# Inverse roots of the norms: from step chains on VectorE to a power on GpSimd

**Profile.** The page is one execution under the profiler, slowest core; times in us unless marked ns, Lnnn a source line. Parts: engine busy times, 40 slices in busy tenths (PEclk is TensorE's granted clock), DMA queues, the critical chain, the costliest instruction groups (busy, mean ns, idle before and its releaser), DMA issues. The chain is left out here.

```text
span 1304.5 us, 16893 instructions
## 1 busy us (share of the span) xinstructions
PE 1140.0 (87%) x6091; PEld 803.6 (62%) x6091; DVE 844.8 (65%) x1637; ACT 662.7 (51%) x1205; POOL 429.4 (33%) x422
## 2 busy tenths in 40 slices
PE   4999999769999999989676786877799997699999
PEld 3666666447777588768553444555578883288644
DVE  5665665438887547623578998427775537657796
ACT  2555555447777521270464875456365525721263
POOL 0677677656553000070521000424045524100000
PEclk9999999879999999899798898889899998999999
DMA  4334334161010036300305000010211103016201
GB/s 139 101 112 144 106 113 142 37 215 31 28 30 1 5 140 227 108 22 1 114 1 202 1 1 1 1 33 2 66 33 51 47 1 130 1 65 217 106 1 65
DMA packets 37985, 92.62 MB, mean 71 GB/s; under 512 B 3598, under 2 KB 18254, under 8 KB 32846
## 3 DMA queue, kind: packets, MB, share of 16 engines
q1 hardware_dynamic: 37902, 91.55, 20.2%
HBM read 83.14 MB, written 8.39 MB: 70 GB/s over the span
## 5 line engine op out<-in xcount | busy, mean ns | idle before, releaser
L589 POOL TENSOR_TENSOR roped<-roped,turned 128x512 f32<-128x512 f32 x96 | 126.7, 1341 | 87.6 <-DVE turned L553 82.8
L1141 POOL MEMSET BIG<- 128x4096 f32 x8 | 27.8, 3512 | 199.8 <-DVE HN L206 199.8
L789 ACT ACTIVATE probs<-PS,nmax 128x257 f32<-128x257 f32 x128 | 59.0, 474 | 28.0 <-DVE nmax L830 28.0
L537 DVE TENSOR_TENSOR qh_low<-PS,qh 128x512 fp32r<-128x512 f32 x32 | 22.1, 691 | 74.7 <-ACT qh L469 74.7
L553 DVE TENSOR_TENSOR roped<-PS,rope_q_sb 128x512 f32<-128x512 f32 x96 | 64.2, 681 | 3.2 <-PE PS L139 3.2
L738 PE MATMUL PS<-kT,BIG 128*128 128x257 f32 x256 | 64.6, 398 | 1.8 <-POOL kT L698 1.2
L137 PE MATMUL PS<-wa_HT,wa_wqk 128*128 128x512 f32 x160 | 63.2, 395 | 2.1 <-DVE wa_HT_low L252 1.6
L830 DVE TENSOR_REDUCE nmax<-PS 128x1 f32<-128x257 f32 x128 | 47.0, 413 | 26.0 <-PE PS L738 25.7
L139 PE MATMUL PS<-wa_HT,wa_wqk_low 128*128 128x512 f32 x160 | 62.8, 392 | 0.0
L138 PE MATMUL PS<-wa_HT_low,wa_wqk 128*128 128x512 f32 x160 | 62.8, 392 | 0.0
L763 PE MATMUL PS<-pT,kr 128*128 128x512 f32 x128 | 60.3, 593 | 0.0
(11 more groups left out here) (303 smaller groups left out, 3271.3 us busy)
## 6 DMA issues: line engine op xcount, KB each, us to landing
piece<-in_ffw SPq DMA_DIRECT2D x16, 1024.0 KB, 5.2
wo<-in_ffw SPq DMA_DIRECT2D x8, 1024.0 KB, 6.5
wa_wo<-in_ffw SPq DMA_DIRECT2D x8, 1024.0 KB, 5.3
f_w<-ternary SPq DMA_DIRECT2D x3, 2048.0 KB, 10.8
wa_raw<-in_wqk SPq DMA_DIRECT2D x20, 256.0 KB, 2.7
wq_raw<-in_wq SPq DMA_DIRECT2D x16, 256.0 KB, 5.3
kv<-in_ctx SPq DMA_DIRECT2D x32, 128.0 KB, 2.1
wo<-in_wo SPq DMA_DIRECT2D x1, 4096.0 KB, 17.0
```

Of the source, the lines that this page charges most:

```text
L589: return pool.tensor_tensor(kept, kept, turned[:, m, half(j)], ALU.add)
L789: act.activation(probs[:, b % 2, g, 0:L], PS[:, g, 0:L], ACT.Exp, bias=nmax[:, b % 2, g:g + 1], accum_out=rsum[:, b % 2, g:g + 1]).then_in ...
```

**Timings so far.**

| what | value |
|---|---|
| time, median of 3 runs | 1306.9 us (1302.89 to 1311.31) |
| profiled execution: time, span | 1306.29 us, 1304.5 us |
| busy: TensorE, VectorE, ScalarE, GpSimd | 1140.0, 844.8, 662.7, 429.4 us |
| mean granted TensorE clock | 0.952 of full |
| first feed-forward with inner norm | about 692 to 808 us |
| centring, scaling and maximum, 8 passes of each | 18.7, 18.8, 18.3 us |

**Reference program.**

```python
def _layernorm(x, axis=-1, eps=1e-05):
    m = jnp.mean(x, axis=axis, keepdims=True)
    v = jnp.var(x, axis=axis, keepdims=True)
    return (x - m) / jnp.sqrt(v + eps)
...
    # the first feed-forward
    h = bitlinear(x, w1, b1)
    h = jax.nn.gelu(h, approximate=False)
    h = layernorm(h, gamma, beta)
    return bitlinear(h, w2, b2)
...
    x = x + _L0_xattn_ref(_layernorm(x, axis=-1), ctx_512, ...)
    x = x + _L0_attn_ref(_layernorm(x, axis=-1), ...)
    x = x + _L0_ffn_ref(_layernorm(x, axis=-1), ...)
    x = x + _L1_xattn_ref(_layernorm(x, axis=-1), ctx_512, ...)
    x = x + _L1_attn_ref(_layernorm(x, axis=-1), ...)
    x = x + _L1_ffn_ref(_layernorm(x, axis=-1), ...)
```

**Modification.** VectorE's two kinds of root chain go. For each tile, GpSimd adds EPS to the variance and raises it to the power -0.5, two instructions on one column of 128; VectorE waits for that tile's root before it uses it. The calls are put into GpSimd's programs: at the start of the first block, in a new GpSimd program of the wide output stages, into the steps of the narrow attention, and into the feed-forward's rounds behind the bias add.

```diff
-        def ln_roots(dve, use, lo, hi):
-            c = Chain(dve, ln_dve, ln_count[0])
-            v = veps[:, lo:hi]
-            dve.wait_ge(ln_agg, use * NT + hi)
-            c.step(dve.tensor_scalar(v, meanvar[:, lo:hi, 1], EPS, None, ALU.add))
-            c.join()
-            newton_root(c, v, rstd[:, lo:hi], rough[:, lo:hi])
-            ln_count[0] = c.n
+        def ln_root(pool, use, t):
+            n, one = use * NT + t, slice(t, t + 1)
+            pool.wait_ge(ln_agg, n + 1)
+            pool.tensor_scalar(veps[:, one], meanvar[:, t, 1:2], 1.0, EPS, ALU.mult, ALU.add).then_inc(ln_eps, 1)
+            pool.wait_ge(ln_eps, n + 1)
+            pool.tensor_tensor(rstd[:, one], veps[:, one], minus_half[:, :], ALU.pow).then_inc(ln_rooted, 1)
...
             if n >= AHEAD:
                 dve.wait_ge(ln_turn, n - AHEAD + 1)
+            dve.wait_ge(ln_rooted, n + 1)
             norm = dve.tensor_scalar(rows, X[:, t, :], meanvar[:, t, 0:1], rstd[:, t:t + 1], ALU.subtract, ALU.mult)
...
         def ln_early(dve, use, quantise=None):
-            ln_roots(dve, use, 0, early_roots[use])
             for t in range(early_rows[use]):
                 ln_rows(dve, use, t, quantise)
...
                 for t in range(NT):
                     tile_stats(dve, 0, t, x_in[t // 2], 16)
-                ln_roots(dve, 0, 0, NT)
...
-                if use and t == early_roots[use]:
-                    ln_roots(dve, use, t, NT)
                 ln_rows(dve, use, t, quantise)
...
                 def _(pool):
+                    pool.memset(minus_half[:, :], -0.5).then_inc(power_set, 1)
+                    pool.wait_ge(power_set, 1)
+                    for t in range(NT):
+                        ln_root(pool, 0, t)
                     pool.wait_ge(const_in, 32)
...
+                @block.gpsimd
+                def _(pool):
+                    for t in range(NT):
+                        ln_root(pool, use, t)
...
-                    in_steps((3, shift), (2, norm))
+                    in_steps((3, shift), (2, norm), (-2, lambda t: ln_root(pool, use + 1, t)))
...
+                    def hidden_root(t):
+                        one = slice(t, t + 1)
+                        pool.wait_ge(square_done, t + 1)
+                        pool.tensor_scalar(hvar[:, one], hsq[:, one], 1.0 / F, EPS, ALU.mult, ALU.add
+                                           ).then_inc(var_done, 1)
+                        pool.wait_ge(var_done, t + 1)
+                        pool.tensor_tensor(root[:, one], hvar[:, one], minus_half[:, :], ALU.pow
+                                           ).then_inc(root_done, 1)
+
+                    for i in ROUNDS:
+                        if tile_in(i):
+                            add_b2(i)
+                        if tile_in(i - 1):
+                            hidden_root(i - 1)
+                        if tile_in(i - 3):
+                            ln_root(pool, use + 1, i - 3)
...
                     def normed(t):
                         one = slice(t, t + 1)
                         c.join()
+                        dve.wait_ge(root_done, t + 1)
...
-                        if i == 0:
-                            ln_roots(dve, use, early_roots[use], NT)
                         if tile_in(i - 3):
                             residual(i - 3)
                         if tile_in(i - 1):
-                            inverse_root(i - 1)
                             centre(i - 1)
```

More of the change, by code:

```diff
@@ L100, in build @@
         negm = sb("negm", [P, 1])
+        minus_half = sb("minus_half", [P, 1])
         masks = sb("masks", [P, 3, S])
@@ L104, in build @@
         veps = sb("veps", [P, NT])
-        rough = sb("rough", [P, NT])
         rstd = sb("rstd", [P, NT])
@@ L128, in build @@
         abs_done = lasting_sem("abs_done")
+        ln_eps, ln_rooted = lasting_sem("ln_eps"), lasting_sem("ln_rooted")
+        power_set = lasting_sem("power_set")
         def split_product(pe, psum, pairs):
@@ L171, in tile_stats @@
             dve.bn_aggr(meanvar[:, t, :], stats[:, t, :]).then_inc(ln_agg, 1)
-        def newton_root(c, v, y, a):
-            dve = c.eng
-            c.step(dve.tensor_scalar(a.bitcast(I32), v.bitcast(I32), 1, None, ALU.logical_shift_right))
-            c.join()
[L179 to L189, removed]
-        def ln_roots(dve, use, lo, hi):
-            c = Chain(dve, ln_dve, ln_count[0])
-            v = veps[:, lo:hi]
-            dve.wait_ge(ln_agg, use * NT + hi)
-            c.step(dve.tensor_scalar(v, meanvar[:, lo:hi, 1], EPS, None, ALU.add))
-            c.join()
-            newton_root(c, v, rstd[:, lo:hi], rough[:, lo:hi])
-            ln_count[0] = c.n
+        def ln_root(pool, use, t):
[4 more added lines that the diff above has]
+            pool.tensor_tensor(rstd[:, one], veps[:, one], minus_half[:, :], ALU.pow).then_inc(ln_rooted, 1)
         def ln_rows(dve, use, t, quantise=None):
@@ L214, in ln_rows @@
             ln_count[0] = c.n
-        early_roots = (0, 7, 6, 7, 6, 7)
         early_rows = (0, 3, 0, 3, 3, 2)
         def ln_early(dve, use, quantise=None):
-            ln_roots(dve, use, 0, early_roots[use])
             for t in range(early_rows[use]):
@@ L1989, in biased_feed_forward @@
                 root = sb(name + "_root", [P, NT], stack=stack)
-                rough = sb(name + "_rough", [P, NT], stack=stack)
                 hmax = sb(name + "_hmax", [P, NT], stack=stack)
@@ L2008, in biased_feed_forward @@
                 square_done = sem(name + "_square")
+                var_done, root_done = sem(name + "_var"), sem(name + "_root_done")
                 h_scaled = sem(name + "_h_scaled")
@@ L2068, in _, with add_b2 @@
                     pool.wait_ge(b2_in, 16)
-                    for t in range(NT):
+                    def add_b2(t):
                         pool.wait_ge(x_scaled, t + 1)
                         pool.tensor_tensor(X[:, t, :], X[:, t, :], b2[:, :], ALU.add).then_inc(bias_done, 1)
+                    def hidden_root(t):
[13 more added lines that the diff above has]
+                            ln_root(pool, use + 1, i - 3)
                 @block.tensor
@@ L2254, in mean @@
                                           ALU.add, ALU.mult).then_inc(mean_done, 1)
[L2256 to L2274, removed]
                     def centre(t):
```

**Forecast.** VectorE was taken to set the feed-forward's pace, with ScalarE close behind. Savings of 13 us there, 2.6 us at the start and 2 us at other norms made about 18 us off 1306.9: 1289 us, range 1280 to 1299.

**After the run.** The edit saved 0.93% of the run time.

The changed kernel took 1294.88 us, the median of 6 runs (1292.49 to 1298.18), against 1307.99 us for the kernel before in 6 runs. The ratio is 0.9907, with a 95% interval of 0.9889 to 0.9926, so 0.9% faster; the two medians differ by 13.1 us. The forecast was 1289 us, with a range of 1280 to 1299 and most of the chance on a gain of over 1%, which the ratio just missed.

A forecast was written before the change was run, and what follows sets the result against it.

The forecast's parts named there:

- VectorE sets the pace in the feed-forward: Feed-forward with the inner norm: VectorE busy 14.28 of 15 us, against 12.29 for TensorE and 11.67 for ScalarE.
- GpSimd's root does not take the chain's place on the path: Feed-forward: squares ready at 743.21, root first read past 751.3; GpSimd otherwise has one bias add of 1.28 us per round.
- the pair: GpSimd's add and power for the inner norm's root, estimated at 1 to 2 us with their waits.
- I count 13 us of the 15.6: Feed-forward: eight rounds each lose a 1.95 us chain, at most 15.6 us; 13 counted because ScalarE is close.
- ScalarE's work as a sum per round: Feed-forward: 10.6 us of ScalarE work per 13.57 us round, plus waits for TensorE; 11.6 us rounds perhaps not reached everywhere.
- 2.6 us at the start and 2 us at the other norms: First norm's chain, 11.36 to 13.99, saves 2.6 us; chains at other norms, mostly beside matmuls, save 2 us together.
- The way to a slower kernel that I named: Inner norm's add and power taking 10 us: rounds lose 3.8 us, gain 1.95, about 1319 us; over 1% slower: 0.06.

**Why the prediction was right in its direction and too high in its size.**

The forecast was about 18 us off: 13 of 15.6 us in the feed-forward, 2.6 us at the first norm, 2 us at the others. The medians differ by 13.1 us.

**The main cause: VectorE sets the pace of the first feed-forward, and four of the eight chains taken from it were on the path.** The whole change has the ratio 0.9907 (0.9889 to 0.9926). With only the inner norm's root on GpSimd the kernel took 1298.61 us (0.9932, 0.9915 to 0.9948). With only four of the eight inner roots there, those of tiles 3, 4, 5 and 7, it took 1295.2 us (0.9916, 0.9895 to 0.9938), which cannot be told from the full change. With only the layer norms' roots moved it was slower, 1310.1 us (1.0024, 1.0011 to 1.0036). Four chains of 1.95 us are 7.8 us; the measured share, 0.84% or 11.0 us with an interval of 8 to 14, lies at or above that. The traces show it without the noise of the other stages: from the first rows to the last residual the feed-forward took 122.5 us in the kernel before, 114.8 us with these four chains gone, 111.8 us with all eight gone, and 113.9 us with the whole change. So in these traces the four are worth 7.7 us, and the other four at most 3.0 us more.

**"VectorE sets the pace in the feed-forward" was right.** In two of the middle rounds the centring passes moved from 13.57 to 11.62 us apart, the chain's whole 1.95 us.

**"GpSimd's root does not take the chain's place on the path" was right.** The squares are ready at 743.47, the root at 744.55, and it is read at 749.92. A kernel that left the inner norm's power out was no faster (ratio 0.9920, 0.9905 to 0.9935). I had given the pair 1 to 2 us; it came out at the lower end, 0.19 and 0.55 us when nothing is in its way, about 1 us with the wait between them.

**The step that failed: "I count 13 us of the 15.6", the eight chains' 1.95 us each, for the feed-forward.** Between its first rows and its last residual the trace shows 113.9 us against 122.5, so 8.6 us. I had allowed for ScalarE's work as a sum per round, and it did hold in the middle. What I had not looked at were the first and last rounds, where VectorE has less of its own to do between two maxima. There it waits for a loop through ScalarE's program. The timeline after, in such a round:

```profile
719.66 0.15 DVE L2225 TENSOR_SCALAR f_hscale<-f_hinv 128x1 f32<-128x1 f32 x1
719.73 2.34 DVE L2266 SCALAR_TENSOR_TENSOR BIG<-BIG,f_nmean,f_gamma 128x2048 f32<-128x2048 f32 x1
719.85 2.09 ACT L2185 ACTIVATE BIG<-BIG,f_magic,f_hscale 128x2048 f32<-128x2048 f32 x1 [2.83 <-DVE f_hscale L2225]
721.85 0.80 ACT L2157 ACTIVATE HN<-HN,f_magic,xscale 128x512 f32<-128x512 f32 x1
722.55 1.09 ACT L2174 ACTIVATE BIG<-PS,xdeq 128x1024 f32<-128x1024 f32 x1
...
723.64 1.10 ACT L2174 ACTIVATE BIG<-PS,xdeq 128x1024 f32<-128x1024 f32 x1
...
724.86 0.21 DVE L2259 TENSOR_SCALAR f_nmean<-f_hsum 128x1 f32<-128x1 f32 x1 [2.79 <-ACT BIG L2174]
```

VectorE's row scale at 719.66 releases the rounding of tile 0; only behind that stands the GELU of tile 2 in ScalarE's program, and VectorE's next mean needs that GELU. From the end of the row scale to the mean are 5.05 us. It has one centring pass of 2.34 us to put there. Before, the chain of 1.95 us stood there too, for nothing; the distance was the same 5.05 us (718.80 to 723.85):

```profile
718.65 0.15 DVE L2220 TENSOR_SCALAR f_hscale<-f_hinv 128x1 f32<-128x1 f32 x1
...
723.85 0.21 DVE L2253 TENSOR_SCALAR f_nmean<-f_hsum 128x1 f32<-128x1 f32 x1 [0.82 <-ACT BIG L2169]
```

In the middle rounds a row norm, a residual and the statistics fill that gap, and the chain came on top. So the chains of tiles 0, 1, 2 and 6 were mostly waiting time already: put back on VectorE, they lengthened the trace from first rows to last centring pass by 1.4 us, out of 7.8 (to the last residual by 3.0 us), and VectorE's waits for the GELU fell from 9.4 to 2.1 us.

My first attempt at naming the free tiles, from the distances between centring passes, was wrong by one tile. With the chain back for tiles 1, 2, 3 and 7 the time rose to 1303.81 us, 8.9 us over the full change. That is not four chains' worth either: two of them met GpSimd's bias add and took 3.0 us each, and 1.7 us were lost where no chain stood.

**"2.6 us at the start and 2 us at the other norms" failed as well, and came to about nothing.** The first rows did come 2.8 us earlier (11.18 against 13.99). It was given back at the ends of stages. A stage ends when every engine has finished its part, and GpSimd now roots the last tile there, after its statistics; before, VectorE left the last one or two tiles' chain to the next stage. At the start of the feed-forward after the change:

```profile
692.37 0.18 DVE L173 BATCH_NORM_AGGREGATE meanvar<-stats 128x2 f32<-128x6 f32 x1
...
692.91 0.55 POOL L180 TENSOR_TENSOR rstd<-veps,minus_half 128x1 f32<-128x1 f32 x1
...
693.88 0.55 DVE L2234 TENSOR_SCALAR HN<-X,meanvar,rstd 128x512 f32<-128x512 f32 x1 [1.33 <-PEq L1272]
```

The first row follows the last statistics by 1.33 us, and by 0.33 us in the kernel before. The waits at stage starts of TensorE, and in the last row of VectorE (us in total, times, longest), before:

```profile
PE PS L285 <- PEq L865: 4.4, 2, 2.4
...
PE PS L1157 <- PEq L2340: 3.5, 1, 3.5
...
PE PS L285 <- PEq L1285: 2.0, 1, 2.0
...
DVE HN L2228 <- PEq L1285: 0.3, 1, 0.3
```

and after:

```profile
PE PS L263 <- PEq L847: 5.9, 2, 2.9
PE PS L1144 <- PEq L2324: 4.5, 1, 4.5
...
PE PS L263 <- PEq L1272: 2.9, 1, 2.9
...
DVE HN L2234 <- PEq L1272: 1.3, 1, 1.3
```

That is 1.5 + 1.0 + 0.9 + 1.0 = 4.4 us over five stage starts, against 2.8 us gained at the first norm. The layer norms' roots bring these waits: with them alone on GpSimd the four rows read 5.9, 4.5, 2.9 and 1.3 us, and with the inner norm's root alone 4.4, 3.9, 2.0 and 0.3. What the late chains that went away inside the next stages were worth was not tried by itself. With the layer norms' roots alone on GpSimd, and the bias add kept out of the chain's way, the kernel took 1307.73 us, ratio 1.0014 (0.9999 to 1.0029).

**The way to a slower kernel that I named did not come.** It needed an add and power of 10 us for the inner norm; the slowest such pair in the trace took 0.19 + 2.51 us, the slowest of a layer norm 2.20 + 2.66 us, and no second pass of VectorE waited for a root.

**What stays open.** The traced executions differ by 8.1 us, the medians by 13.1. Between two executions some microseconds also come and go with the granted clock: from 572 to 576 us it was 0.60 in the trace after and 1.00 in the one before, and with four chains put back on VectorE the second layer's two attentions took 6.5 us less (407.4 against 413.9) though their code was the same, at the higher clock. So differences of a few microseconds between these times are not all the edit's, and whether the layer norms' roots add anything to the inner norm's (0.9907 against 0.9932, with overlapping intervals) is open. How their part divides into early and late gains was not tried by itself.

**What to carry to other kernels.**

Before small steps are taken off the busiest engine, read what it does right behind them in each round: steps that are followed by a wait for another engine are free already, and here that was four of eight rounds. Work handed to an idle engine must also be looked at where a stage ends: here an add and a power after the last tile's statistics made each next stage wait 0.75 to 1.0 us longer. And putting a new instruction ahead of an old one in an idle engine's program moves the old one to another time, where it may collide. Before a chain is called dear or free, compare the one stage in both traces: 6.5 us came and went in stages that no edit had touched.

**What was not expected.**

VectorE and GpSimd shut each other out, for some of their instructions, for as long as one runs. With only the layer norms' roots moved, a VectorE step of 0.22 us (two inputs in SBUF, one column) that started at 749.59 beside a GpSimd add of 1.26 us took 1.26 us, and the feed-forward stage took 128.3 us in place of 122.5; with that add a round earlier, 123.5. The other way round, in the changed kernel GpSimd's small add for the layer norm took 2.20 us and its power 2.66 us beside VectorE's passes, where 0.19 and 0.55 us are usual:

```profile
747.56 2.32 DVE L2266 SCALAR_TENSOR_TENSOR BIG<-BIG,f_nmean,f_gamma 128x2048 f32<-128x2048 f32 x1
747.73 2.20 POOL L178 TENSOR_SCALAR veps<-meanvar 128x1 f32<-128x1 f32 x1 [3.17 <-DVE meanvar L173]
...
749.92 2.35 DVE L2273 SCALAR_TENSOR_TENSOR BIG<-BIG,f_root,f_beta 128x2048 f32<-128x2048 f32 x1
750.01 2.66 POOL L180 TENSOR_TENSOR rstd<-veps,minus_half 128x1 f32<-128x1 f32 x1
```

The small add ends at 749.93, with the pass that ends at 749.88, and the power at 752.67, 0.4 us after the pass that ends at 752.27. VectorE's statistics and its residual out of PSUM, beside which the bias add of 1.28 us ran in the kernel before, took their usual 0.69 and 0.75 us. Of GpSimd's instructions, the power of 0.55 us beside VectorE's chain stretched no step: in the kernel with the layer norms' roots alone, steps of two inputs at 749.14 and 749.39 took their usual 0.22 and 0.16 us inside the power from 749.05 to 749.60. The bias add also stretched VectorE's passes over 128x2048: 3.15 us in place of 2.35 where four chains were put back, 2.73 us at 737.91 in the changed kernel, with the add running from 737.23 to 738.49.

The Trainium skill, page "SBUF — State Buffer", section Terms, says of the port pair that VectorE and GpSimd share that it is held for the full instruction and that "the loser **fully blocks**, it doesn't share bandwidth". The rows of the adds agree: 1.26 us against 1.26 us, and 2.20 us to the end of the pass. The steps beside the power do not; why is open.
